# Copies of the row below: from VectorE to GpSimd, from the piece of blocks 16 to 19 on

**Trace summary.** One profiled execution on the slowest core, in us unless ns is written; L12 is line 12 of the kernel. 1 busy time (PEld: TensorE's weight loads), 2 busy tenths in 40 slices (PEclk: granted clock), 3 DMA queues, 4 the chain that ended last, 5 costly groups with the idle time before them and its releaser, 6 DMA issues.

```text
span 124.4 us, 1566 instructions; the slowest of 8 cores (123.0 to 124.4 us)
## 1 busy us (share of the span) xinstructions
PE 62.2 (50%) x625; PEld 37.8 (30%) x625; DVE 72.2 (58%) x97; ACT 61.6 (50%) x66; POOL 20.4 (16%) x50
## 2 busy tenths in 40 slices
PE   0001000000110000159999999999999999998000
PEld 0001000000110000125545556565666666664000
DVE  0005000006950007995659999999999999999100
ACT  4005000006920007993679999999999996000000
POOL 3000000000000000000017677751331331000000
PEclk9999999999999999999999999999999999999965
DMA  3998899899998979899503689988999998999991
GB/s 95 296 373 269 269 379 364 300 364 348 316 395 285 348 273 316 283 348 335 201 3 124 267 348 365 355 336 355 368 357 356 358 334 327 375 372 345 334 351 74
DMA packets 6343, 38.11 MB, mean 306 GB/s; under 512 B 704, under 2 KB 1600, under 8 KB 5440
## 3 DMA queue, kind: packets, MB, share of 16 engines
q1 hardware_dynamic: 6336, 38.01, 88.2%
HBM read 19.14 MB, written 18.87 MB: 306 GB/s over the span
## 4 chain that ended last, share of the span: by engine, by line
DMA 37%; PE 29%; DVE 22%; ACT 2%; SPq 1%; issue 0%; DVEq 0%; POOL 0%
DMA matrix_and_image<-x_pieces 37%; PE psum L307 22%; DVE matrix_and_image L218 14%; PE psum L272 6%; DVE sums L185 5%; DVE win_b L208 3%; ACT win_b L244 2%; PE psum L280 1%; SPq L171 1%; DVEq L71 0%; POOL win_a L261 0%; ACT scaled_totals L234 0%; PE psum L284 0%
## 5 line engine op out<-in xcount | busy, mean ns | idle before, releaser
L307 PE MATMUL psum<-win_a,sign_weights 128*64 128x384 fp8e4 x288 | 49.1, 328 | 0.5 <-DVE win_b L208 0.2
L307 PE MATMUL psum<-win_b,sign_weights 128*64 128x384 fp8e4 x288 | 49.1, 328 | 0.0
L185 DVE TENSOR_REDUCE sums<-matrix_and_image 128x1 f32<-128x3072 f32 (+3 forms) x11 | 20.5, 1895 | 41.6 <-DMA matrix_and_image<-x_pieces 41.6
L218 DVE TENSOR_TENSOR matrix_and_image<-psum,matrix_and_image 128x768 f32<-128x768 f32 (+1 forms) x53 | 44.0, 864 | 0.0
L229 ACT ACTIVATE psum<-matrix_and_image 128x3072 f32<-128x3072 f32 (+3 forms) x11 | 17.3, 1571 | 41.3 <-DMA matrix_and_image<-x_pieces 40.8
L244 ACT ACTIVATE win_b<-matrix_and_image,minus_mean 128x1536 fp8e4<-128x1536 f32 (+1 forms) x28 | 37.2, 1383 | 0.0
L307 PEld LDWEIGHTS psum<-win_a,sign_weights 128*64 128x64 bf16 x288 | 29.4, 109 | 19.3 <-DVE win_b L208 7.0
L280 PE MATMUL psum<-sums,matrix_and_image 128*128 128x2 f32 x18 | 4.6, 326 | 51.9 <-DVE sums L185 51.9
L307 PEld LDWEIGHTS psum<-win_b,sign_weights 128*64 128x64 bf16 x288 | 29.5, 109 | 0.0
L262 POOL COPY win_a<-win_b 32x384 int32<-32x384 int32 (+2 forms) x28 | 13.4, 477 | 80.0 <-ACT win_b L244 79.3
L280 PEld LDWEIGHTS psum<-sums,matrix_and_image 128*128 128x128 f32 x18 | 4.7, 304 | 53.7 <-DVE sums L185 41.0
(11 more groups left out here) (13 smaller groups left out, 2.9 us busy)
## 6 DMA issues: line engine op xcount, KB each, us to landing
matrix_and_image<-x_pieces SPq DMA_DIRECT2D x2, 6144.0 KB, 36.9
out_rows<-matrix_and_image SPq DMA_DIRECT2D x18, 384.0 KB, 3.4
out_rows<-matrix_and_image SPq DMA_DIRECT2D x8, 768.0 KB, 5.8
out_rows<-matrix_and_image SPq DMA_DIRECT2D x3, 1536.0 KB, 7.7
matrix_and_image<-x_pieces SPq DMA_DIRECT2D x3, 768.0 KB, 53.3
matrix_and_image<-x_pieces SPq DMA_DIRECT2D x1, 1600.0 KB, 9.1
matrix_and_image<-x_pieces SPq DMA_DIRECT2D x1, 1536.0 KB, 50.6
out_rows<-matrix_and_image SPq DMA_DIRECT2D x4, 192.0 KB, 4.5
```

Source lines behind the costliest of these rows:

```text
L185: nc.vector.tensor_reduce(total, part, AX.X, ALU.add).then_inc(dve_summed, 1)
L218: nc.vector.tensor_tensor(in_blocks[:, first:end], psum[:, bank:bank + end - first, 0:W], in_blocks[:, first:end], ALU.add).then_inc(added, 1)
L307: done = nc.tensor.matmul(psum[tile * TILE:(tile + 1) * TILE, k % BANKS, 0:W], sign_weights[:, at:at + TILE], window[:, start:start + W], ...
```

**Timings so far.**

| what | value |
|---|---|
| time, median of 3 runs | 126.26 us (126.02 to 126.35) |
| the profiled execution's own time | 126.25 us |
| its span on the slowest core | 124.4 us (cores: 123.0 to 124.4) |
| PE busy | 62.2 us (50%) |
| DVE busy | 72.2 us (58%) |
| ACT busy | 61.6 us (50%) |
| POOL busy | 20.4 us (16%) |
| HBM read, written | 19.14 MB, 18.87 MB |

**Task.**

```python
def ste_sign(t):
    return t + lax.stop_gradient(jnp.sign(t) - t)
...
xb = ste_sign(x)
wb = ste_sign(W)
out = lax.conv_general_dilated(xb, wb, window_strides=(1, 1), padding=[(1, 1), (1, 1)], ...)
...
# --- layer 0 (conv_preact) ---
x = x + _L0_conv_ref(_gn(x), L0_conv_W)
```

**Patch.** Pieces 0 to 8 (blocks 0 to 15) keep their copy of the row below on VectorE. From piece 9 on GpSimd makes it, waits first for that piece's three rows, and TensorE waits for a semaphore of GpSimd's instead. While GpSimd itself copies the three rows (up to piece 15), the copy below stands ahead of the copy of the rows above of the piece before; from piece 16 on it stands behind it.

```diff
@@ -33,6 +33,7 @@
 
 DVE_ROWS = 3
 POOL_ROWS = 16
+DVE_BELOW = 9
 
 
 LEADS = (1, 2, 0, 2) + (3,) * (len(ADDS) - 4)
@@ -103,7 +104,7 @@
         signed = sem("signed")
         dve_rows, pool_rows, act_rows = sem("dve_rows"), sem("pool_rows"), sem("act_rows")
         pool_above = sem("pool_above")
-        below_copied = sem("below_copied")
+        below_copied, pool_below = sem("below_copied"), sem("pool_below")
         convolved, added, stored = sem("convolved"), sem("added"), sem("stored")
 
         in_blocks = image.rearrange("p (k w) -> p k w", w=W)
@@ -160,6 +161,10 @@
             if i < DVE_ROWS:
                 return dve_rows, i + 1
             return (pool_rows, i + 1 - DVE_ROWS) if i < POOL_ROWS else (act_rows, i + 1 - POOL_ROWS)
+
+        def row_below_is_copied(i):
+
+            return (below_copied, i) if i < DVE_BELOW else (pool_below, i + 1 - DVE_BELOW)
 
         block = stack.enter_context(nc.Block())
 
@@ -210,7 +215,7 @@
 
             piece = 0
             for g, (first, end) in enumerate(adds):
-                while piece < len(copies) and copies[piece][0] <= end + LEADS[g]:
+                while piece < DVE_BELOW and copies[piece][0] <= end + LEADS[g]:
                     copy_piece(piece)
                     piece += 1
                 dve.wait_ge(convolved, g + 1)
@@ -259,10 +264,19 @@
                 pool.wait_ge(signed, i + 1)
                 if DVE_ROWS <= i + 1 < POOL_ROWS:
                     nc.gpsimd.tensor_copy(*rows(i + 1)).then_inc(pool_rows, 1)
-                nc.gpsimd.tensor_copy(*above(i)).then_inc(pool_above, 1)
+                if i + 1 < POOL_ROWS:
+                    if i + 1 >= DVE_BELOW:
+                        pool.wait_ge(*rows_are_copied(i + 1))
+                        nc.gpsimd.tensor_copy(*below(i + 1)).then_inc(pool_below, 1)
+                    nc.gpsimd.tensor_copy(*above(i)).then_inc(pool_above, 1)
+                else:
+
+                    nc.gpsimd.tensor_copy(*above(i)).then_inc(pool_above, 1)
+                    pool.wait_ge(*rows_are_copied(i + 1))
+                    nc.gpsimd.tensor_copy(*below(i + 1)).then_inc(pool_below, 1)
 
             pool.wait_ge(pool_above, len(signs))
-            pool.wait_ge(*rows_are_copied(len(copies) - 1))
+            pool.wait_ge(pool_below, len(copies) - DVE_BELOW)
             nc.gpsimd.memset(words_b[row_0, BLOCKS - 1:BLOCKS, data], 0).then_inc(last_zeroed, 1)
 
         @block.tensor
@@ -297,7 +311,7 @@
                     if k == BLOCKS - 1:
                         pe.wait_ge(last_zeroed, 1)
                     elif k + 1 in copy_of_first:
-                        pe.wait_ge(below_copied, copy_of_first[k + 1])
+                        pe.wait_ge(*row_below_is_copied(copy_of_first[k + 1]))
                     if k - 1 in sign_of_first:
                         pe.wait_ge(pool_above, sign_of_first[k - 1] + 1)
                     for dx in range(TAPS):
```

**Forecast.** The output DMA was taken to bound the end in blocks 16 to 95; 126.26 us less 0.1, a quarter of its 0.4 us of room, gave about 126.15 us, range 125.6 to 126.7.

**Effect.** The kernel now needs 0.66% more time.

| | median of all executions | ratio to the kernel before, 95% interval |
|---|---|---|
| kernel before | 127.08 us (22 executions) | 1 |
| changed kernel | 127.92 us (22 executions) | 1.0066 (1.0039 to 1.0093) |

The change made the kernel slower by 0.66%. The first three executions of before gave 126.26 us; on this and later chips its median was 126.9 to 128.9 us, so only ratios within one chip are compared. The ratios leave out executions in which the cores of one die lagged at a lower clock and those over 1.5% above the fastest of the same kernel, which takes out 4 of the changed kernel's 22 here, 6 of its 12 when it was repeated and 7 of 13 in the last experiment, with the profiled ones of those two.

What follows compares the result with a forecast made beforehand.

Steps and rivals of the forecast that it cites:

- VectorE's chain and TensorE are nearly even: Four blocks, 73 to 86 us: TensorE 2.01 us, VectorE 2.0 with its copy; additions may end 0.3 to 0.5 us earlier.
- 115 to 120 us as a stretch in which no engine works: After the last addition at 115.0 us: DMA share 0.99 at 341 GB/s; transfers go on about 7 us more.
- 27.65 us for 55 blocks: From 85.9 us TensorE runs 27.65 us without a break, so removing VectorE's copies gains nothing there.
- the output DMA is full: Blocks 16 to 95: the output DMA carries the end and could use earlier additions only where it had room.
- a share of 0.81 between 72 and 74 us: As blocks 16 to 95 begin: DMA at 318 GB/s, room of 0.19 of 2 us, 0.4 us.
- the 0.1 us of gain counted for it: A quarter of the DMA's 0.4 us of room, taken off 126.26 us.
- backlog: Transfers outlasting the last addition by about 7 us; additions finished earlier would only lengthen this queue.
- The rival it named: GpSimd's copies stretched from 1.57 to 2.3 us a piece, giving 127.2 us; chance of slower by over 0.3%: 0.20.

Runs made afterwards that it cites:

- the last experiment: Changed kernel with the VectorE filler held to the old pace, plus 576 satisfied waits in TensorE's program; ratio 1.0043 (0.9993 to 1.0093) to the kernel before.

**Why the prediction was wrong.**

The forecast was 126.15 us, no change that can be measured, from 126.26; the kernel became slower, by 0.66% (0.39 to 0.93%).

A part of the distance between 126.15 and the 127.92 us of the changed kernel does not come from the change: the forecast started from three executions at 126.26 us, and the median of all 22 of the kernel before is 127.08.

*The main cause.* VectorE's additions now come faster, and the last DMA engine ends later for it. With additions that end 48.45 us after the first one begins, instead of 49.85, the even cores need 4.63 us for the last 3% of the output (the tail), instead of 2.58; the first 97% take 54.95 us instead of 54.89. Two runs part this cause from GpSimd's new work. With all of GpSimd's new copies kept, but a filler on VectorE that restored the old pace (49.99 us), the tail was 2.75 us and the time that of the kernel before, 0.9994 (0.9951 to 1.0037). With the copies left out altogether and GpSimd's work and its two late instruction packets as before, the additions took 48.46 us and the even cores' tail was 4.24 us. Over all seven traces of kernels with TensorE's program unchanged, the even cores' tail is 2.58 to 3.18 us where the additions took 49.85 us or more, and 4.24 to 4.63 us where they took 48.5, with and without GpSimd's copies. So the length of the tail goes with the pace of the additions, and neither GpSimd's copies nor its third instruction packet is needed for a long one.

The evidence has its limits. Each tail is that of one execution, and the one of the kernel before was among its fastest. Side by side on one chip, in executions near their medians, the changed kernel had 4.27 us and the same kernel with a filler that slowed the additions to 50.69 us had 3.05, a difference of 1.2 us and not 2.05; on another chip a spare copy on VectorE (50.94 us) and no copy at all (48.46 us) gave 3.18 and 4.24. The times do not by themselves tell the pace from GpSimd's work: without the copies the ratio was 1.0029 (0.9981 to 1.0077), for the changed kernel repeated 1.0026 (0.9980 to 1.0072). Nor do the even cores' spans over all executions: on average 0.4 us above the kernel before without the copies, 0.8 us for the changed kernel repeated, 0.4 us with the filler at the old pace, each with a standard error of about 0.25 us. So a share of GpSimd in the lost time is not excluded. With a TensorE program made longer by 576 waits, the kernel took 1.0155 (1.0097 to 1.0213) of the time before, and with the filler added 1.0043 (0.9993 to 1.0093); but over all executions the medians are 1.015 and 1.014, and only the even cores' spans (on average 2.5 and 1.3 us above those of the kernel before) and their tails (5.29 and 4.33 us) show that the slower pace helps, in part.

*Where the change acts.* The forecast said that VectorE's chain and TensorE are nearly even, so that 0.3 to 0.5 us come out, between 73 and 86 us, and nothing after. (It also read 115 to 120 us as a stretch in which no engine works; the 0.46 us of VectorE in it are the end of the last addition, at 115.46 us, and nothing hangs on them.) The additions gained 1.40 us, about 1.0 of it up to 86 us and 0.4 behind. Two sizes were off. From 86 us on TensorE was read as running without a break at its own rate, 27.65 us for 55 blocks, but that was VectorE's pace, 2.00 us for four blocks; freed of the copies it went to 1.96 us, as eleven additions of the changed kernel in a row show (10.77 us, two for four blocks):

```profile
89.89 10.77 DVE L223 TENSOR_TENSOR matrix_and_image<-psum,matrix_and_image 128x768 f32<-128x768 f32 x11
```

And before 86 us not every copy on VectorE took its undisturbed 0.26 us of the chain: two took 0.57 and 0.54, each begun while GpSimd was at a copy of its own (since 78.85 and 85.13 us; by their own records they took 0.65 and 0.60 us instead of 0.34). From the chain of the kernel before:

```profile
78.99 0.57 DVE win_b L208
...
85.32 0.54 DVE win_b L208
```

Where VectorE's copy began first (at 72.92 and 74.92 us), it kept its 0.34 us and GpSimd's, begun within it, took 0.64 and 0.63 us instead of 0.50; the first of them:

```profile
72.99 0.64 POOL L261 COPY win_a<-win_b 96x384 int32<-96x384 int32 x1 [0.40 <-ACT win_b L244]
```

The Trainium skill says in "SBUF — State Buffer", section on the two separate sides, that VectorE and GpSimd share a pair of ports as an exclusive lock, held by whichever starts first; the traces agree in these pairs, and in that a filler took 0.54 us beside a busy GpSimd and 0.27 us later, while the additions, which read PSUM, kept 0.87 us.

*What the saving is worth.* The forecast said that the output DMA is full and would swallow nearly all of it. That held for the bulk: the cores moved about 350 GB/s before and after. The Trainium skill gives about 358 GB/s a core when both cores of a pair stream, in "HBM Reference", section Specifications (TRN2), and the trace agrees: 353 GB/s between 80 and 90 us at a share of 0.92, 357 at 0.99. So a share of 0.92 left no free capacity. Where the forecast saw room, a share of 0.81 between 72 and 74 us, the changed kernel's slowest core reached 0.89, but the 0.1 us of gain counted for it does not appear: the first 97% took as long as before.

*The step that failed.* The forecast took the DMA as one resource that drains a backlog, and held that additions finished earlier would only lengthen the backlog, at no cost. It put the cost of a longer tail at nothing; it was 2.05 us on the even cores in the two traces, and 0.84 us in the medians of the time. A transfer has ended when the slowest of 16 engines has ended, and what the earlier additions removed was the pauses (shares of 0.91 to 0.94 between 76 and 90 us, then 0.96 to 1.02). The rows that it rested on are means over the 16 engines, and no mean shows which one is behind.

*The rival it named*, GpSimd's copies stretched by VectorE to 2.3 us a piece, did not happen: they took 0.50 us each, 1.5 us a piece. Its outcome, a slower kernel, came about another way.

*What stays open.* What makes one engine late is not settled. A TensorE program longer by 576 waits, with one more 16 KB instruction packet in the trace, made the even cores' tail 5.29 us instead of the 4.27 beside it and the time 1.0155 of that before. "Runtime: NRT & Kernel Launch" of the Trainium skill, in its section on instruction fetch, says that a sequencer fetches its next 16 KiB block through a DMA queue of its own and that this is mostly hidden; the trace shows these packets, five in either kernel, but here one more was not hidden. The 1.0 us fits such a packet's time, 1.4 us by estimate from the profile's 0.4% of 16 engines' 127.3 us for six of them. The traces do not say which engine carries them, so that the late engine is that one is argued, not shown; nor is it explained why the odd cores, with the same program, did not change (123.6 us against 123.7). That the late engine catches up in the pauses is inferred from pace, share and tail, and not every trace goes along: with the filler held to the old pace the shares between 76 and 90 us were 0.94 to 1.00, partly those of the changed kernel, and the tail was short all the same; with the longer program too, 0.94 to 1.02 and a tail of 4.33 us. No run changed the pauses alone. Nor is the spread of one kernel's executions explained (126.02 to 128.50 us before, 126.87 to 129.58 changed).

**What to carry to other kernels.**

Where a stretch ends with DMA engines draining, look at its last microseconds one by one: a share that falls to 0.06 (one engine of 16) for nearly 2 us says that the mean rate isn't what ends the kernel: one late engine does. Relieving an engine that feeds a saturated DMA did not raise the rate here (about 350 GB/s before and after), and it cost time at the end; before such a change ask what the last engine, not the average one, gets from it. And a filler meant to restore a pace has to be timed beside the engines it runs with. Last, compare traces of executions whose times lie alike in their kernels' spread: a fast execution of one kernel beside a slow one of the other showed a tail longer by 2.05 us, a pair near their medians 1.2 us.

**What the runs showed of the hardware.**

- A longer instruction stream alone can cost output time: 576 satisfied waits on TensorE left the additions' stretch at 48.50 us (48.46 beside it) and moved the time, as a ratio to the kernel before, from 1.0026 (0.9980 to 1.0072) to 1.0155 (1.0097 to 1.0213); in the medians of all executions, from 1.0075 to 1.015.
- The even cores of the chip bear it: with that program their spans averaged 126.9 us (125.3 without it), the odd ones' 123.6 (123.7).
- A DMA share of 0.92 can go with the full rate (353 GB/s, against 357 at 0.99).
- A short VectorE operation whose operands all lie in SBUF took 0.54 us beside a GpSimd that copies without pause, and 0.27 us without, and GpSimd's copies stayed at 0.50 to 0.53 us; a GpSimd copy begun within one of VectorE's took 0.63 and 0.64 us instead of 0.50.
